# The first weight loaded in four pieces among single x tiles, split as they land, with the first transposes inside the products

**Trace summary.** How to read it: one execution, slowest core, us unless ns; L and a number is a source line. 1 busy time by engine, 2 the same in 40 slices (tenths; PEclk the granted TensorE clock), 3 DMA queues, 4 the chain that set the end, 5 groups by cost and what they waited for, 6 DMA issues and landing times. The chain is left out here.

```text
span 2696.2 us, 30466 instructions
## 1 busy us (share of the span) xinstructions
PE 2568.3 (95%) x11940; PEld 2067.1 (77%) x11940; DVE 1099.4 (41%) x2162; ACT 715.7 (27%) x937; POOL 593.6 (22%) x535
## 2 busy tenths in 40 slices
PE   6999999999999999999999999699996899899998
PEld 5877777777777777888887777577775677687776
DVE  5363333344300013444455565244444573443323
ACT  2211111111111111343443343344442120222111
POOL 0000000000377701222234444222220441000101
PEclk9999999999999999999999999799997999899999
DMA  7322322222233234666777776333345641431202
GB/s 219 101 74 78 104 74 74 74 74 77 75 92 95 82 122 127 194 214 215 216 238 246 253 218 205 93 78 78 78 125 125 194 134 47 147 103 58 89 4 69
DMA packets 171993, 334.50 MB, mean 124 GB/s; under 512 B 61960, under 2 KB 98969, under 8 KB 167258
## 3 DMA queue, kind: packets, MB, share of 16 engines
q1 hardware_dynamic: 133624, 216.58, 27.3%
q0 software_dynamic: 38112, 115.90, 14.2%
q10 hardware_dynamic: 130, 0.27, 0.0%
HBM read 239.98 MB, written 92.69 MB: 123 GB/s over the span
## 5 line engine op out<-in xcount | busy, mean ns | idle before, releaser
L42 PE MATMUL p_ring<-p_whi,p_xT_hi 128*125 128x512 f32 x1760 | 703.2, 400 | 1.1 <-DVE p_wlo L392 1.1
L43 PE MATMUL p_ring<-p_wlo,p_xT_hi 128*125 128x512 f32 x1760 | 693.8, 394 | 0.0
L44 PE MATMUL p_ring<-p_whi,p_xT_lo 128*125 128x512 f32 x1760 | 693.4, 394 | 0.0
L44 PEld LDWEIGHTS p_ring<-p_whi,p_xT_lo 128*125 128x125 f32 x1760 | 326.8, 186 | 83.2
L42 PEld LDWEIGHTS p_ring<-p_whi,p_xT_hi 128*125 128x125 f32 x1760 | 326.5, 185 | 78.9 <-issue 1.5
L43 PEld LDWEIGHTS p_ring<-p_wlo,p_xT_hi 128*125 128x125 f32 x1760 | 326.6, 186 | 77.3
L436 POOL DMA_INDIRECT p_grow<-mid_y,slot_row x180 | 223.6, 1242 | 512.2 <-PE p_ps_t L759 458.5
L392 DVE TENSOR_TENSOR p_wlo<-p_raw,p_whi 128x1024 fp32r<-128x1024 f32 x104 | 126.9, 1223 | 496.6 <-ACT p_whi L388 496.6
L473 ACT ACTIVATE p_stage<-p_ring 125x512 f32<-125x512 f32 x160 | 95.7, 598 | 761.3 <-PE p_ring L44 761.3
L638 DVE SCALAR_TENSOR_TENSOR p_glo<-p_grow,slot_rc,p_ghi 128x1024 fp32r<-128x1024 f32 x180 | 230.5, 1280 | 129.2 <-ACT p_ghi L483 128.8
L483 ACT ACTIVATE p_ghi<-p_grow,slot_rc 128x1024 fp32r<-128x1024 f32 x180 | 201.2, 1146 | 267.9 <-PE p_ps_t L759 170.1
(11 more groups left out here) (189 smaller groups left out, 3397.8 us busy)
## 6 DMA issues: line engine op xcount, KB each, us to landing
p_raw<-in_w SPq DMA_DIRECT2D x26, 2048.0 KB, 9.4
mid_y<-p_stage SPq DMA_DIRECT2D x160, 240.0 KB
raw<-in_w SPq DMA_DIRECT2D x10, 2048.0 KB, 8.2
mid_tm<-p_stage SPq DMA_DIRECT2D x60, 240.0 KB
a_qk<-mid_qkT SPq DMA_DIRECT2D x20, 512.0 KB, 5.1
a_v<-mid_tm SPq DMA_DIRECT2D x160, 64.0 KB, 2.2
mid_qkT<-p_stage SPq DMA_DIRECT2D x64, 125.0 KB
mid_attnT<-a_att SPq DMA_DIRECT2D x10, 512.0 KB, 3.3
```

The costliest lines, as they stand in the source:

```text
L42: nc.tensor.matmul(out, a[0], b[0], start=first, stop=False)
L43: nc.tensor.matmul(out, a[0], b[1], start=False, stop=False)
L44: return nc.tensor.matmul(out, a[1], b[0], start=False, stop=last)
```

**Starting point.**

| what | us |
|---|---|
| median of 3 runs (lowest, highest) | 2695.44 (2691.95, 2697.47) |
| the profiled execution, its own time | 2697.95 |
| its span in the trace | 2696.2 |
| PE matmul busy | 2568.3 (95%) |
| DVE busy | 1099.4 (41%) |
| ACT busy | 715.7 (27%) |
| PE waiting for a normalised tile before a turn, in the whole span | 22.0 in 2 waits |
| first 75 us: one weight quarter, high part (ACT) and low part (DVE), mean | 1.05 and 1.22 |
| first 75 us: one tile, high part (ACT) and low part (DVE), mean | 1.01 and 1.20 |
| first 75 us: statistics of one half tile (DVE), mean | 0.68 |
| the eight transposes of one tile, at 10.11 us and at 33.98 us | 1.90 and 1.02 |

**Task.**

```python
xn = _layernorm(x, axis=-1)
...
for r in range(weight.shape[0]):
    mask = (edge_type == r).astype(x.dtype)
    sums = jax.ops.segment_sum(msgs * mask[:, None], dst, num_segments=n)
    ...
    out = out + mean @ weight[r]
```

**Modification.** The groups of x tiles become (0), (1), (2), (3, 4), (5, 6, 7), (8, 9). The first half weight is loaded in four pieces of two blocks each, with a semaphore for each, in the order tile 0, piece 0, tile 1, piece 1, tile 2, piece 2, piece 3; each piece is split into high and low part when it has landed. On DVE and ACT the splits stand among the first tiles' steps. The turns of tiles 1, 2 and 3 move from between the units into the middle of the unit before (after four of the eight blocks); tile 1's turn stood ahead of the first unit before. From the fourth unit on a turn precedes the unit as before.

```diff
--- before.py
+++ after.py
@@ -211,7 +211,7 @@
     def x_tile(t):
         return x_a[:, t, :] if t < NT - 2 else x_b[:, t - (NT - 2), :]
 
-    GROUPS = ((0,), (1, 2), (3, 4), (5, 6, 7), (8, 9))
+    GROUPS = ((0,), (1,), (2,), (3, 4), (5, 6, 7), (8, 9))
     TABLE_FROM, COUNT_AFTER = 22, 17
     NJ = EJ // JU
 
@@ -225,6 +225,7 @@
         ps_src, ps_dst, ps_cnt, ps_base = (ps_t[:, i, :] for i in range(4))
         x_landed = [sem(f"x_landed{i}") for i in range(len(GROUPS))]
         w_landed = [sem(f"w_landed{s}") for s in range(2)]
+        w_first = [sem(f"w_first{c}") for c in range(4)]
         bias_landed = [sem(f"bias_landed{s}") for s in range(2)]
         bqk_landed, edges_landed = sem("bqk_landed"), sem("edges_landed")
         consts, pconst = sem("consts"), sem("pconst")
@@ -335,9 +336,14 @@
                 sp.wait_ge(u_evac, w + 1)
                 copy_rows(sp, window_rows(w), ust[w % 2][:, :], u_stored[w % 2])
 
-            load_x(0)
-            load_w(0)
-            for i in range(1, len(GROUPS)):
+            def load_first(c):
+                sp.dma_start(raw[0][:, 2 * c:2 * c + 2, :], io["w"][plan.step(0)][:, 2 * c:2 * c + 2, :]).then_inc(w_first[c], 16)
+
+            for c in range(3):
+                load_x(c)
+                load_first(c)
+            load_first(3)
+            for i in range(3, len(GROUPS)):
                 load_x(i)
             load_w(1)
             for g in range(n_units):
@@ -381,8 +387,10 @@
                     sp.sem_inc(ov["waited"], 1)
 
         def split_hi(act, i, c):
-            if c == 0:
-                act.wait_ge(w_landed[i % 2], 16 * (i // 2 + 1))
+            if i == 0:
+                act.wait_ge(w_first[c], 16)
+            elif c == 0:
+                act.wait_ge(w_landed[i % 2], 16 * ((i + 1) // 2))
                 if i >= 2:
                     act.wait_ge(gemm_done, plan.last[i - 2] + 1)
             act.activation(whi[i % 2][:, 2 * c:2 * c + 2, :], raw[i % 2][:, 2 * c:2 * c + 2, :], ACT.Copy).then_inc(w_hi, 1)
@@ -484,17 +492,19 @@
                                ).then_inc(a_hi, 1)
 
             root(0)
+            split_hi(act, 0, 0)
+            high(0)
+            split_hi(act, 0, 1)
             root(1)
-            high(0)
-            for c in range(4):
-                split_hi(act, 0, c)
+            split_hi(act, 0, 2)
+            split_hi(act, 0, 3)
             high(1)
             root(2)
             for t in range(NT):
                 if 1 <= t < NT - 1:
                     high(t + 1)
-                if t in (2, 4):
-                    root(t // 2 + 2)
+                if t in (1, 3, 5):
+                    root(3 + t // 2)
                 evacuate(t)
                 if t >= 6:
                     if t == 6:
@@ -554,24 +564,28 @@
                                   xT_hi[:, :, sl].bitcast(F32).rearrange("p (b k) t -> p b k t", b=2),
                                   ALU.subtract).then_inc(xT_lo_ready, 1)
 
-            statistics(0)
-            normalise(0)
-            statistics(1)
-            normalise(1)
-            normalise(2)
-            low(0)
-            for c in range(4):
-                split_lo(dve, 0, c)
-            low(1)
-            done = 2
-            for i in range(2, len(GROUPS)):
+            def tiles(i):
                 statistics(i)
                 for t in GROUPS[i]:
                     normalise(t)
-                for _ in range(2):
-                    low(done)
-                    done += 1
-            for t in range(done, NT):
+
+            tiles(0)
+            low(0)
+            split_lo(dve, 0, 0)
+            split_lo(dve, 0, 1)
+            tiles(1)
+            split_lo(dve, 0, 2)
+            split_lo(dve, 0, 3)
+            low(1)
+            tiles(2)
+            low(2)
+            tiles(3)
+            low(3)
+            tiles(4)
+            low(4)
+            low(5)
+            tiles(5)
+            for t in range(6, NT):
                 low(t)
             for c in range(4):
                 split_lo(dve, 1, c)
@@ -740,6 +754,8 @@
                 if g >= 4:
                     wait_evacuated(pe, g - 4)
                 for kb in range(KB):
+                    if g < 3 and kb == KB // 2:
+                        turn(g + 1)
                     if x == 0 and kb % 2 == 0:
                         pe.wait_ge(w_lo, 4 * i + kb // 2 + 1)
                     if kind == "qk":
@@ -777,7 +793,7 @@
 
             turn(0)
             for g in range(n_units):
-                if g + 1 < NT:
+                if 3 <= g < NT - 1:
                     turn(g + 1)
                 gemm(g)
                 if g == COUNT_AFTER:
```

**Outcome.** New time over old: 0.9974, so close to no change.

| | before | after |
|---|---|---|
| median of 17 runs each, us | 2697.17 (2691.95 to 2699.29) | 2689.50 (2685.84 to 2695.00) |
| ratio, 95% interval | | 0.9974 (0.9967 to 0.9982) |
| span of the profiled execution, us | 2696.2 | 2685.1 |

The ratio is worth 7.0 us (4.9 to 8.9 us) of 2697.17. The two profiled executions lie 11.1 us apart, more than that: the one of before, 2697.95 us, was the 12th of 17 by time, the one of after, 2686.81 us, the third fastest of 17.

The account below looks back on a forecast made before the run. The change was taken to act only on the first 50 us, where PE waits for DVE, which waits for data: 5.4 us won by the fifth unit, less 0.9 us for slow landing, is 4.5 us: 2690.9 us, range 2685.0 to 2696.5.

Parts of the forecast that it names:

- The likelier class of the forecast: Whole kernel: time within 0.2% of before, chance 0.55.
- class of over 0.2%: Whole kernel: faster by over 0.2%, chance 0.38.
- price for slow landing: Loads at the start: pieces among x rows of 4 KB may land 2 to 3 us later, priced at 0.9 us.
- chain of steps: First five units: DVE's step durations added up; products 11 us earlier, fifth unit near 48.6 against 54.05 us, 5.4 us won.
- PE waits for DVE, which waits for data: First 50 us: PE nearly idle from 10.11 to 26.93 us, as DVE normalised tiles 1 and 2 before splitting the weight.
- Products near 16 us: Start: tile 0 turned by 12.0 us, its parts and the first low quarter follow, products begin 11 us earlier.
- third unit waiting for its turn until 36.2 us: Third unit: the pair of tiles (3, 4) lets it wait for its turn until 36.2 us.
- fifth unit at 48.6 us: Fifth unit: begins near 48.6 us after the triple and its low part, against 54.05 us before; 5.4 us won.
- the same bytes land by 18.87 us in both orders: Loads at the start: the same bytes have landed by 18.87 us before and after the change.
- A microsecond won here should reach the end: After the first 50 us: PE stays busy without a gap, so time won at the start should reach the end.
- The strongest way to slower: First units: waits keep PE at half rate until the fourth unit, which begins near 53.7 instead of 47.6 us; 2701.5 us.

**Why the prediction was right.**

The change won 7.0 us (ratio 0.9974, interval 4.9 to 8.9 us); the forecast was 4.5 us and 2690.9 us, and the kernel took 2689.5 us. The time came out nearer than the win: the forecast started from a time before of 2695.44 us, the median of three runs, where 17 runs gave 2697.17, and 4.5 us lie just outside the interval. The likelier class of the forecast, within 0.2% (chance 0.55), did not come; the win was 0.26%, in the class of over 0.2% (chance 0.38). The mechanism was right; the sum was 0.9 us too low by its price for slow landing and 0.85 us by its chain of steps.

The main cause is that VectorE now makes the first low quarters of the weight before it touches tiles 1 and 2, together with the turns that no longer stand ahead of the first unit: TensorE's first product comes at 15.03 instead of 26.93 us, and 6.26 us of that are left when the fifth unit is done. With the first weight loaded whole again but the new order, the single tiles and the new place of the turns kept, 5.05 of the 6.26 us stayed in the trace and 6.2 us by time.

- "PE waits for DVE, which waits for data": right, and the order with the turns is what mattered. With the new order alone (weight whole, turns between the units) the first product came 4.8 us earlier than before and two traces showed 3.27 and 2.41 us at the fifth unit. With the new loads alone it came 2.9 us earlier, since VectorE waited for tile 2 until 17.96 us before it made a low quarter, and 1.67 us were left at the fifth unit. The times of these two (0.5 and 3.2 us; 3.5 us) do not tell them apart.
- The turns inside the units: with them put back the trace showed 3.43 us, so they carry 2.8 of the 6.26 us. Between the units, tile 1's turn stands ahead of the first product: it waits for the normalised tile until 19.55 us, and the product comes at 21.14 us. As turns inside the units with the old order were not tried, how the win divides between order and turns stays open.
- Products near 16 us, third unit waiting for its turn until 36.2 us, fifth unit at 48.6 us: measured 15.03, 35.66 and 47.75 us. The chain added up from the durations of VectorE's steps was 0.5 to 1.0 us late. Of that 0.53 us is tile 0, which was turned at 9.58 instead of 10.11 us; the rest is not traced. At the fifth unit the chain gave 5.4 us where 6.26 were won.
- The term that was mis-sized: "pieces with such rows may land 2 to 3 us later, which I price at 0.9 us", on the premise that "the same bytes land by 18.87 us in both orders". The pieces did land slowly, at 219 to 302 GB/s, and the last one at 20.3 us, later than the 18.87 us at which the same bytes had landed before. But the sum was charged 0.9 us for it where the pieces won: with the weight whole the first product came 1.1 us later and the fifth unit 1.2 us later, mainly because its first quarter could only be split at 11.7 us, when all of it was there, against 7.8 us for the first piece; 0.29 us of it is that tile 0 was turned later. This rests on one trace of each; the times of the two kernels (6.2 and 7.0 us won) do not part them. Without the price the sum was 5.4 us, nearer to the 6.26 of the trace.
- "A microsecond won here should reach the end": at the storing of the counts 6.22 of 6.26 us were there. In the kernels with a part undone it was the same: 5.0 of 5.05 us with the weight whole, 1.6 of 1.67 with the new loads alone, 3.4 of 3.43 with the turns put back, 3.2 of 3.27 and 2.4 of 2.41 with the order alone. To the end it is shown by time, within the intervals, for the change; the order alone came out as 0.5 us in one set of runs and 3.2 us in another.
- The strongest way to slower, that the waits keep PE at half rate until the fourth unit, did not happen. After the change the products started 0.43 us apart for the first eight (once 0.56) and 0.23 us apart from the tenth at 18.91 us on, and the short waits later (0.2 to 1.6 us) did not bring the slow spacing back.

The Trainium skill, page "DMA: Bandwidth & Descriptors", section "Bandwidth", advises loads of 1 MiB or more for three quarters of the peak rate. Its table is of loads that GpSimd issues, and these are issued by SyncE. This case's rates point the same way: one load of 2 MB ran at 393 to 452 GB/s in its best slices, the stretch in which pieces of 512 KB flow among tiles at 219 to 302; whether the size or the mixing does it, no run here separates. By that rule the whole load would be the better one; the first product came 1.1 us later with it.

The Trainium skill, page "TensorE: Matmul & The Clock Gate", section "What's actually happening", has two clock states, 1.2 and 2.4 GHz, with the slow one the default. The spacings of 0.43 and 0.23 us agree with that, although the granted clock of those windows reads 1.00, the full 2.4 GHz.

**What to carry to other kernels.**

At a kernel's start look at what the slowest helper engine does before the first product and put there only what that product needs. Here that order, with the turns moved so that they no longer stand ahead of the product, kept 5.05 of 6.26 us in the trace without the loads in pieces; the loads without it kept 1.67 us. When an early stage is won back, walk the helper's next steps by their durations: of 11.9 us of earlier start 6.3 us stayed, and the rest went into waits for VectorE (3.1 us), a turn that moved behind the first product (1.1 us), and a slower start and smaller losses at the waits (1.45 us). For wins of 0.1 to 0.3% read a mark in the trace behind the changed stretch as well as the time, because the time of one kernel came out as 0.9998 and 0.9988 in two sets; and read the mark in two traces, because it scatters by 0.7 to 0.9 us.

**What the runs showed of the hardware that was not expected.**

- The same bytes in one load and in four: loaded whole behind tile 0, 2 MB had landed at 11.7 us, and tile 1 behind it was there at or before 17.05 us, when VectorE took it without a wait. In pieces among the tiles the last piece of 512 KB landed at 20.3 us. DMA rate of the kernel with the whole load and the new order, 40 slices of 0 to 45 us:

```profile
GB/s 0 58 251 342 256 413 452 393 313 227 261 135 219 291 262 229 244 218 248 218 229 218 218 204 233 218 226 255 208 248 244 309 393 371 364 370 379 370 299 198
```

- The number of products at half rate differed, and not only between kernels: 6 and 9 took 0.6 us or more in two executions of the kernel before, 5 and 9 in two of the kernel with the order alone, 8 after the change, 12 with the weight loaded whole, 9 with the turns put back, and 13 with the loads alone, where PE had been idle for 7.27 us ahead of them. At 0.2 us for each (0.43 against 0.23 us) that moves the start of a kernel by up to 1.6 us; the granted clock of these stretches reads 1.00 all the same.
- Two traces of the same kernel differed by 0.7 us (before) and 0.9 us (order alone) at the fifth unit. This count makes most of it: the first products lie only 0.21 and 0.02 us apart, and from the first to the 24th product it is 6.82 and 7.33 us in the kernel before, 6.54 and 7.41 us with the order alone.
- Tile 0 was turned at 9.47 to 9.61 us in the three executions with the weight in pieces and at 9.71 to 10.11 us in the five with the weight whole, so 0.1 to 0.6 us of what the pieces won may lie there; why it lands earlier stays open.
